# A two-layer decoder with routed experts: the blank fill on ScalarE's queue, whole row pairs for the scatters, and deeper buffers in the block loop

### What is the reference?

```python
x = x + L0_attn(layernorm(x)); x = x + L0_xattn(layernorm(x), ctx); x = x + L0_ffn(layernorm(x))
x = x + L1_attn(layernorm(x)); x = x + L1_xattn(layernorm(x), ctx)
flat = layernorm(x).reshape(-1, 256)
logits = flat @ router_w.T
topk_scores, topk_idx = jax.lax.top_k(logits + router_bias, 2)
topk_scores = jax.nn.softmax(topk_scores, axis=-1)
combine = zeros((N, 16)).at[arange(N)[:, None], topk_idx].add(topk_scores)
hidden = silu(einsum('nd,kde->nke', flat, gate_proj)) * einsum('nd,kde->nke', flat, up_proj)   # experts of width 128
out = einsum('nk,nkd->nd', combine, einsum('nke,ked->nkd', hidden, down_proj))
out = out + (silu(flat @ sh_gate.T) * (flat @ sh_up.T)) @ sh_down.T                           # shared expert, width 256
x = x + out
```

### What was edited?

- The blank fill is issued by ScalarE, once the setup's sigmoids are done, with the partition as the outer dimension and the block as the next one; before, SyncE issued it with the block outside.
- "rows" holds each row twice, each copy with room for its two marks. The rows are stored twice; VectorE makes all marks of a sequence in two operations, and two more DMAs store them (8 bytes a row).
- Three loads (six for the last sequence, into areas of weights no longer needed) bring all 16 tiles with their marks, and GpSimd issues the 16 scatters without waiting in between. ScalarE, GpSimd and VectorE wait for all 16 in the first part of the next trip.
- For the last sequence the ranks are computed behind the third of four shared-expert units instead of the fourth, and VectorE computes the slots ahead of its part of the fourth unit.
- The block loop has eight gather buffers and six result buffers (the fetched expert weights keep three). VectorE no longer copies the destinations: GpSimd uses them where they were gathered, and a gather waits for the scatter of the block that had its buffer.

The core of the diff ("..." marks what is left out):

```diff
-ROW_BUFFERS, GATHERED, HELD = 3, 4, 3
+GATHERED, HELD, FETCHED = 8, 6, 3
...
-            nc.sync.dma_start(small[:, 297:298], io["r_twice"]).then_inc(*up("constants_loaded", by=16))
-            nc.sync.dma_start(io["sorted"].rearrange("(n p two) c -> n p (two c)", p=P, two=2), io["blank"][0:1].broadcast_to([BLOCKS, P, 2 * WIDTH])) \
-                .then_inc(*up("blanked", by=16))
+            nc.sync.dma_start(small[:, 520:520 + 2 * NT], io["r_twice"]).then_inc(*up("constants_loaded", by=16))
 
...
+            blocks_of = io["sorted"].rearrange("(n p two) c -> p n (two c)", p=P, two=2)
+            nc.scalar.dma_start(blocks_of, io["blank"][0].unsqueeze(1).broadcast_to([P, BLOCKS, 2 * WIDTH])).then_inc(*up("blanked", by=16))
...
-                    if a == "own" and n == A.places - 1 and m.trip:
-                        for k in range(ROW_BUFFERS):
-                            act.wait_ge(*at(ROW_SENT[k], "before"))
...
+            if m.trip:
+                act.wait_ge(*at("rows_sent", "before"))
             keys_high(0)
...
+            if m.trip:
+                pool.wait_ge(*at("rows_sent", "before"))
             for k in range(KD):
...
+            if m.trip:
+                dve.wait_ge(*at("rows_sent", "before"))
             queries_low(0)
...
+        marks = small[:, 488:488 + 4 * NT].bitcast(U32).rearrange("p (i two m) -> p i two m", two=2, m=2)
+        destination_base = small[:, 520:520 + 2 * NT].rearrange("p (i two) -> p i two", two=2)
...
-                nc.sync.dma_start(rows_of("rows", b, HT * half, HT * (half + 1)), xn[:, HT * half:HT * (half + 1), :]).then_inc(*up("rows_stored", by=16))
+                kept_rows = io["rows"][b, P * HT * half:P * HT * (half + 1), :, 0:D].rearrange("(i p) two d -> p i two d", p=P)
+                for j in range(2):
+                    nc.sync.dma_start(kept_rows[:, :, j, :], xn[:, HT * half:HT * (half + 1), :]).then_inc(*up("rows_stored", by=16))
...
+            sp.wait_ge(*at("unit_vector", "marked"))
+            for j in range(2):
+                nc.sync.dma_start(io["rows"][b, :, j, D:].rearrange("(i p) m -> p i m", p=P), marks[:, :, j, :].bitcast(F32)).then_inc(*up("marks_stored", by=16))
+            if not more():
+                rows_sync("last", b, last_pairs)
...
-                pool.wait_ge(*at("unit_vector", "choices_kept"))
-                slots_gpsimd("last")
-                rows_gpsimd("last", B - 1, LAST_ROWS)
...
+                if u == 2 and not more():
+                    rank_tensor("last", 6)
                 if u >= 2:
                     down(u - 2)
+            if not more():
+                pe.wait_ge(*at("unit_scalar", "places_copied", "last"))
             down(2)
-            if not more():
-                pe.wait_ge(*at("unit_vector", "multiplied", 2))
...
-            if not more():
-                rank_scalar("last", 0)
...
-                    for k in range(ROW_BUFFERS):
-                        dve.wait_ge(*at(ROW_SENT[k], "before"))
-                nc.vector.tensor_copy(choice_index.rearrange("p (two i) -> p two i", two=2), index[:, :, 0:2].rearrange("p i two -> p two i")) \
-                    .then_inc(*up("unit_vector", "choices_kept"))
+                    dve.wait_ge(*at("rows_sent", "before"))
+                nc.vector.tensor_copy(marks[:, :, :, 0], index[:, :, 0:2])
...
-                for u in range(1, UNITS):
-                    unit(u)
+                unit(1)
+                unit(2)
                 slots_vector("last")
...
+            if tag == "last":
+                dve.wait_ge(*at("unit_vector", "slots_found", tag))
+                for o in (first_choice, second_choice):
+                    ins = nc.vector.tensor_tensor(o, o, places, ALU.mult)
+                own(ins)
+                own(nc.vector.tensor_reduce(slot_numbers, both_choices, AX.X, ALU.add))
+                nc.vector.tensor_copy(slots, slot_numbers).then_inc(*up("unit_vector", "last_slots"))
...
@@ -2228,46 +2240,42 @@
...
-        def rows_sync(tag, b, buffers):
-            sp.wait_ge(*(at_before("rows_stored") if tag == "before" else at("rows_stored")))
-            for n in range(2 * NT):
-                k = n % ROW_BUFFERS
-                if n >= ROW_BUFFERS:
-                    sp.wait_ge(*at(ROW_SENT[k], tag, n - ROW_BUFFERS))
-                nc.sync.dma_start(buffers[k][:, 0:D], io["rows"][b, P * (n // 2):P * (n // 2 + 1), :]).then_inc(*up(ROW_READ[k], tag, n, by=16))
-
-        def rows_gpsimd(tag, b, buffers):
+        near_pairs = [(work[:, at0:at0 + 2 * WIDTH * n].rearrange("p (i c) -> p i c", i=n), i0, n) for at0, i0, n in ((tables.at, 0, 3), (8192, 3, 3), (23808, 6, 2))]
+        flat_resident = lambda name: resident[name].rearrange("p " + " ".join("abc"[:len(resident[name].shape) - 1]) + " -> p (" + " ".join("abc"[:len(resident[name].shape) - 1]) + ")")
+        last_pairs = [(flat_resident(name)[:, 0:2 * WIDTH * n].rearrange("p (i c) -> p i c", i=n), i0, n)
+                      for name, i0, n in (("qkv", 0, 2), ("qkv1", 2, 2), ("kv_geo", 4, 1), ("cos", 5, 1), ("sin", 6, 1), ("pair_spread", 7, 1))]
+
+        def rows_sync(tag, b, pairs):
+            for name in ("rows_stored", "marks_stored"):
+                sp.wait_ge(*(at_before(name) if tag == "before" else at(name)))
+            if tag == "before":
+                sp.wait_ge(*at_before("unit_tensor", "down", UNITS - 1))
+            for view, i0, n in pairs:
+                nc.sync.dma_start(view, io["rows"][b, P * i0:P * (i0 + n)].rearrange("(i p) two c -> p i (two c)", p=P)).then_inc(*up("pairs_read", tag, by=16))
+
+        def rows_gpsimd(tag, b, pairs):
             if tag == "before" and m.trip == 1:
                 pool.wait_ge(*at_setup("blanked"))
-            for n in range(2 * NT):
-                i, j, k = n // 2, n % 2, n % ROW_BUFFERS
-                marks = buffers[k].bitcast(U32)
-                if n >= ROW_BUFFERS:
-                    pool.wait_ge(*at(ROW_SENT[k], tag, n - ROW_BUFFERS))
-                nc.gpsimd.tensor_copy(marks[:, D:D + 1], choice_index[:, NT * j + i:NT * j + i + 1])
-                pool_own(nc.gpsimd.tensor_scalar(marks[:, D + 1:D + 2], twice, float(2 * (T * b + P * i) + j), None, ALU.add))
-                pool.wait_ge(*at(ROW_READ[k], tag, n))
-                nc.gpsimd.indirect_dma_start(out=io["sorted"], out_offset=bass.IndirectOffsetOnAxis(ap=slots[:, NT * j + i:NT * j + i + 1], axis=0),
-                                             in_=buffers[k], in_offset=None, bounds_check=BLOCKS * BLOCK - 1, oob_is_err=False) \
-                    .then_inc(*up(ROW_SENT[k], tag, n, by=16))
-            for k in range(ROW_BUFFERS):
-                m.values[(m.trip, ROW_SENT[k], tag)] = m.count[ROW_SENT[k]]
-
-
-
+            if tag == "last":
+                pool.wait_ge(*at("unit_vector", "last_slots"))
+            pool.wait_ge(*at("pairs_read", tag))
+            for view, i0, n in pairs:
+                for i in range(i0, i0 + n):
+                    for j in range(2):
+                        nc.gpsimd.indirect_dma_start(out=io["sorted"], out_offset=bass.IndirectOffsetOnAxis(ap=slots[:, NT * j + i:NT * j + i + 1], axis=0),
+                                                     in_=view[:, i - i0, WIDTH * j:WIDTH * (j + 1)], in_offset=None, bounds_check=BLOCKS * BLOCK - 1, oob_is_err=False) \
+                            .then_inc(*up("rows_sent", tag, by=16))
...
+        CHUNK_LANDED = PAIR_LANDED
 
...
-                    if s >= HELD:
-                        act.wait_ge(*at("unit_tensor", "block_down", s - HELD))
-                    nc.scalar.copy(fetched[s % HELD], experts[:, bass.ds(number * (3 * D), 3 * D)])
+                    if s >= FETCHED:
+                        act.wait_ge(*at("unit_tensor", "block_down", s - FETCHED))
...
-            for s in range(BLOCKS + 2):
-                if s < BLOCKS:
-                    k = s % HELD
-                    pairs = gathered[s % GATHERED].bitcast(U32).rearrange("p (two c) -> p two c", two=2)
-                    dve.wait_ge(*at(PAIR_LANDED[s % GATHERED], s))
-                    if s >= HELD:
-                        dve.wait_ge(*at(OUT_SENT[k], s - HELD))
-                    nc.vector.tensor_copy(destinations[k], pairs[:, :, D + 1]).then_inc(*up("unit_vector", "destined", s))
...
-                pool.wait_ge(*at("unit_vector", "destined", n))
+                pool.wait_ge(*at(PAIR_LANDED[n % GATHERED], n))
                 pool.wait_ge(*at("unit_vector", "block_out", n))
+                marks_of = gathered[n % GATHERED].bitcast(U32)
                 for j in range(2):
-                    ins = nc.gpsimd.indirect_dma_start(out=io["chosen"], out_offset=bass.IndirectOffsetOnAxis(ap=destinations[n % HELD][:, j:j + 1], axis=0),
...
                                                        in_=block_out[n % HELD][:, D * j:D * (j + 1)], in_offset=None, bounds_check=2 * B * T - 1, oob_is_err=False)
```

(99 more changed lines are left out.)

### Where does the old version spend its time?

How to read it: one execution, slowest core, us unless ns; L and a number is a source line. 1 busy time by engine, 2 the same in 40 slices (tenths; PEclk the granted TensorE clock), 3 DMA queues, 4 the chain that set the end, 5 groups by cost and what they waited for, 6 DMA issues and landing times. The chain is left out here.

```text
span 3576.8 us, 43349 instructions
## 1 busy us (share of the span) xinstructions
PE 2812.9 (79%) x16020; PEld 1432.7 (40%) x16020; DVE 2063.5 (58%) x4125; ACT 1738.5 (49%) x2521; POOL 642.3 (18%) x1136
## 2 busy tenths in 40 slices
PE   6100049999999799999997999999979999994663
PEld 4100024543336445433464445334635443353552
DVE  7000047468857765688576557884865579841214
ACT  3100016565664465656644666566546565762321
POOL 1000012101003421010043220100522211004332
PEclk9555569999999999999998999999989999996886
DMA  4000112202201222022013220210131202123224
GB/s 145 27 27 27 38 38 38 45 1 37 32 19 52 57 39 43 1 36 37 21 51 60 33 41 1 45 28 26 57 58 28 37 11 36 28 83 126 90 84 158
DMA packets 112274, 164.66 MB, mean 46 GB/s; under 512 B 33295, under 2 KB 61438, under 8 KB 111501
## 3 DMA queue, kind: packets, MB, share of 16 engines
q1 hardware_dynamic: 104479, 145.02, 18.2%
q0 software_dynamic: 7584, 16.87, 1.3%
HBM read 67.43 MB, written 44.73 MB: 31 GB/s over the span
## 5 line engine op out<-in xcount | busy, mean ns | idle before, releaser
L823 DVE TENSOR_REDUCE small<-psum 128x1 f32<-128x512 f32 (+6 forms) x1856 | 1128.0, 655 | 657.3 <-PE psum L676 461.8
L783 ACT ACTIVATE work<-psum 128x1024 f32<-128x1024 f32 (+5 forms) x1024 | 917.2, 936 | 409.0 <-PE psum L700 308.1
L670 PE MATMUL psum<-work 96*128 96x512 bf16 (+4 forms) x2688 | 647.3, 310 | 476.0 <-DMA work<-work 450.0
L670 PEld LDWEIGHTS psum<-work 96*128 96x128 bf16 x2688 | 237.9, 98 | 967.1 <-issue 494.8
L700 PE MATMUL psum<-work 99*128 99x512 bf16 (+4 forms) x2048 | 562.6, 358 | 16.2 <-ACT work L783 12.4
L734 PE MATMUL psum<-work 128*32 128x512 f32 (+4 forms) x4480 | 508.4, 525 | 1.6 <-ACT work L783 1.4
L796 ACT COPY work<-psum 48x128 bf16<-48x128 bf16 x96 | 24.4, 254 | 553.8 <-PE psum L751 553.6
L871 POOL CAST small<-small 128x16 bf16<-128x16 f32 x96 | 18.9, 197 | 1365.0 <-DVE small L830 797.8
L700 PEld LDWEIGHTS psum<-work 99*128 99x128 bf16 (+1 forms) x2048 | 177.6, 97 | 199.0 <-ACT work L783 67.8
L839 DVE RECIPROCAL small<-psum 128x16 f32<-128x16 f32 x96 | 24.7, 258 | 271.7 <-PE psum L743 271.7
L734 PEld LDWEIGHTS psum<-work 128*32 128x32 f32 (+1 forms) x4480 | 106.5, 108 | 176.6 <-issue 147.2
(11 more groups left out here) (340 smaller groups left out, 4175.1 us busy)
## 6 DMA issues: line engine op xcount, KB each, us to landing
work<-work SPq DMA_DIRECT2D x640, 96.0 KB, 3.0
sorted<-in_blank SPq DMA_DIRECT2D x1, 12126.0 KB
work<-sorted SPq DMA_DIRECT2D x47, 258.0 KB, 2.6
work<-rows SPq DMA_DIRECT2D x64, 128.0 KB, 2.1
work<-chosen SPq DMA_DIRECT2D x8, 1024.0 KB, 13.5
work<-in_x SPq DMA_DIRECT2D x8, 512.0 KB, 4.5
rows<-xn SPq DMA_DIRECT2D x8, 512.0 KB, 2.9
base<-x SPq DMA_DIRECT2D x6, 512.0 KB, 3.1
```

The lines of the kernel that those rows point to most:

```text
L670: ins = nc.tensor.matmul(dst[:, c * n:(c + 1) * n], A.q_pair[0:ROWS, slot, h, P * i:P * (i + 1)], A.k_of(pair, h)[0:ROWS, s0:s0 + n], star ...
L783: nc.scalar.activation(probs[0:size, n % A.places, :, 0:P * many], banks(2 * (n % 2), 2)[0:size, :, 0:P * many], ACT.Exp, scale=DH ** -0.5 ...
L823: nc.vector.tensor_reduce(tops[:, pair % 2, places[0]:places[-1] + 1:step], src, AX.X, ALU.max) \
```

### How long did it take before?

| | |
|---|---|
| time, median of 3 runs (lowest to highest) | 3579.82 us (3578.93 to 3581.39) |
| the profiled execution: its own time, span of its profile | 3578.02 us, 3576.8 us |
| TensorE matmul busy | 2812.9 us (79%) |
| VectorE busy | 2063.5 us (58%) |
| ScalarE busy | 1738.5 us (49%) |
| GpSimd busy | 642.3 us (18%) |
| mean DMA rate | 46 GB/s |

### What did the forecast say?

SyncE's queue was taken to bound the kernel at the start, and PE to bound the block loop once VectorE's waits went. Sum: 3580 - 390 - 45 - 12 - 77 = 3056 us; predicted 3050 us, between 3015 and 3100 us.

### Did it help?

The edit saved 16.3% of the run time.

The changed kernel takes 2997.1 us (median of 4 runs, 2996.49 to 3002.26); the kernel before, in the same comparison, 3580.27 us. The ratio is 0.8374, with a 95% interval of 0.836 to 0.8389: 583 us less. The profiled execution of the changed kernel has a span of 3001.0 us, 575.8 us less than before.

A forecast was written before the change was run, and what follows sets the result against it.

The forecast's parts named there:

- The main cause, the blank fill: Kernel start: fill on ScalarE's queue, partition by partition, so head copies no longer stand behind it; 385 to 395 us back.
- The fallback for a fill still on one engine: Kernel start, milder failure: the fill stays on one engine and slows the copies, leaving about 3200 us.
- The other way to a slower kernel: Fill holds ScalarE, new scatter waits add some 10 us per trip, loop stays at 5.7 us: about 3605 us; slower 0.02.
- The three trips with early scatters: Later trips: 16 scatters back to back take about 22 us, done before the casts needing GpSimd; 45 us saved.
- The last scatters: Last stage, between experts and blocks: earlier ranks and row pairs in place save 12 us of 52, mark stores taking some back.
- The block loop: 47 blocks, 270 us: PE bounds next, near 4.1 us a block instead of 5.74, taking 193 us and saving 77.
- Six result buffers remove that: Block loop: six result buffers remove VectorE's 203.8 us of waiting for landed results.

### Why the direction was right and the size too small

The forecast was 3050 us, between 3015 and 3100 us; the kernel took 2997.1 us (before: 3580.27 us). The terms of its sum came to 524 us of savings, and the profiled spans show 576.

**The main cause, the blank fill: right in size (390 us forecast, 395.1 us measured), with one of its two reasons wrong.** Two thirds of the gain is the start of the kernel. Before, the fill of 12 MB ran through one DMA engine (6.3% of the time of 16) at 27 GB/s, and the first head copy behind it was held for 287 us at issue and landed later still. With the partition as the outer dimension it goes in 6032 packets and lands in 50 us, ahead of the first copy. The forecast said that on ScalarE's queue the copies would no longer stand behind the fill, and that in its new order it would land early if it spread over the engines; it did not tell the two apart. The runs do: with the fill back on SyncE's queue in the new order the kernel took 3000.96 us, and with the fill on ScalarE's queue in the old order 3342.05 us. The order is the cause; once it is right, the move to another queue adds nothing that the runs show.

The Trainium skill, "DMA: Bandwidth & Descriptors", section "Why a DMA increments its semaphore by 16 and not by 1", says that a transfer goes over the largest number of engines, up to 16, that divides the size of the slowest dimension on both sides. By that rule 47 blocks outside give one engine and 128 partitions sixteen. The traces agree: 6.3% of 16 engines before, and after the change 65.7% of them from 20 to 90 us, which is more than ten engines' time.

**The fallback for a fill still on one engine: right in kind, too mild.** The prediction put a fill on one engine that slows the copies at about 3200 us, with no sum for it, and the kernel with the old order on ScalarE's queue took 3342 us: the copies, on another queue than the fill, took 15.1 us instead of 3.0 while it lasted, and the longest of PE's waits for them was 93.8 us. The other way to a slower kernel, a fill that holds ScalarE, did not come: ScalarE issued it in 0.67 us, and the first head copy was issued at 89.67 us.

The Trainium skill, "DMA: Bandwidth & Descriptors", section "Issuing engines are not separate DMA queues", says that transfers from all issuing engines run on the same 16 DMA engines and interleave. The trace agrees, with those 15.1 us on a queue that the fill did not use.

**The three trips with early scatters: right (45 us forecast, 47.7 us measured), the size in part by luck.** The 16 scatters of a sequence run back to back, 1.29 us from one to the next where nothing disturbs them, take 24 to 26 us (22 forecast), and end 9 to 14 us before GpSimd has the data that it needs for the heads; before, they ran over 52 us and the heads waited for them. The forecast took 45 of some 55 us of waits for copies that it had left for these trips, without a sum. The measured number is read from the two traces; this part was not run alone.

**The last scatters: the term was too small (12 us forecast, 20.2 us measured).** The first scatter comes 18.7 us after the first silu of the shared expert instead of 22.8, and the first gather 21.9 us after the first scatter instead of 38.0. The forecast had no sum for its 12 us; the closer spacing of the 16 scatters alone (1.29 us from one to the next instead of 2.36) is worth 16. That the stores of the marks would take some of the gain back was right: SyncE waited 2.6 us for them before it could load the row pairs, and the last of these loads is what the first scatter waited for. The trace of the kernel with the fill back on SyncE's queue names that load; in the trace of the changed kernel the wait is put down to a VectorE operation, but the slots were ready at 2778.59 us, 2.7 us before the scatter. This part was not run alone either.

**The block loop: this step failed (77 us forecast, 112.6 us measured), and it alone is 36 of the 52 us that the sum was short.** Some 5 of the 36 are only where the piece is cut: the forecast counted the loop from 3271 us on, and the table counts it from the first gather at 3266.16 us. The other 31 are the loop itself, 162 us instead of 193. That VectorE's wait for landed results set the pace was right, and that PE bounds the loop next was right too: where it runs undisturbed PE has no idle time. The cost of a block on PE was wrong: its 182 busy microseconds, 3.87 a block, were taken as work that cannot shrink, and rounded up to 4.1 us. The loop then took 3.45 us a block on average, and where it runs undisturbed PE goes round in 3.02 us. PE of the changed kernel, timeline:

```profile
2867.11 0.60 PE L2316 MATMUL psum<-ident,work 128*128 128x128 f32 x4
2867.54 1.89 PE L2327 MATMUL psum<-work 128*128 128x256 f32 x8
2869.27 1.03 PE L2340 MATMUL psum<-work 128*128 128x256 f32 x4
2870.13 0.60 PE L2316 MATMUL psum<-ident,work 128*128 128x128 f32 x4
```

Each group starts before the end shown for the one ahead of it. The busy time depends on how the loop runs: with three result buffers and VectorE's copy of the destinations put back PE was busy for 184 us at a mean granted clock of 0.87 (a mix of its levels, 1.2 and 2.4 GHz), and without the copy 148 us at 0.95. Windows tell the clock and the overlap of groups apart: the whole loop of the kernel before and one block of it at full clock, then ten blocks of the changed kernel (columns: stretch, its length, busy PE, PEld, DVE, ACT, POOL, then the granted clock as a share of full speed, DMA share, GB/s).

```profile
3266.00:3541.00 275.00, 183.90 (x752) 143.53 (x752) 53.26 (x141) 81.58 (x142) 92.19 (x94) 0.87 0.29 88
3442.40:3448.35 5.95, 3.30 (x16) 2.59 (x16) 1.14 (x5) 1.70 (x3) 1.96 (x2) 1.00 0.24 70
```

```profile
2870.10:2900.36 30.26, 30.26 (x161) 26.71 (x160) 11.11 (x21) 17.01 (x30) 19.46 (x20) 1.00 0.51 156
```

At full clock, but with waits between its groups, a block had PE busy for 3.30 us, which makes 155 us for 47; run without waits it takes 3.02 us, which makes 142. An estimate from these: the old loop spent 29 us more than that (183.9 - 155) at the lower clock and the new one 6 (148.4 - 142), so that of the 35.5 us by which PE's busy time fell some 22 are the clock, and some 13 the overlap of groups that no longer wait. The forecast named the granted clock of 0.87 and made nothing of it in its sum. The other 20 us of the loop (162 - 47 x 3.02) lie at its ends and in one gap at 2857 us, where a gather lands late and PE waits 4.4 us for it; the loads of the kept rows were issued just ahead of it.

**"Six result buffers remove that", the wait for landed results: true, but so does the other half of the edit, VectorE's copy of the destinations left out.** With three buffers and no copy the kernel took 2997.3 us, with six and the copy 2994.2 us, with three and the copy 3113.46 us. The cause was a wait in program order: ahead of its copy for block s VectorE waited for the scatter of block s-3, and the product and the results of the blocks between stood behind that copy, so no result could move meanwhile. One round of it in the kernel before (VectorE's copy, its copy of results, GpSimd's two scatters of them, VectorE's next copy):

```profile
3447.84 0.17 DVE L2364 COPY work<-work 128x2 uint32<-128x2 uint32 x1 [4.81 <-DMA chosen<-work]
...
3448.28 0.68 DVE L2377 COPY work<-psum 128x512 f32<-128x512 f32 x1
...
3449.74 0.98 POOL L2397 DMA_INDIRECT chosen<-work  x1 [3.67 <-DVE work L2377]
...
3451.03 0.98 POOL L2397 DMA_INDIRECT chosen<-work  x1 [0.30 <-issue]
...
3453.57 0.17 DVE L2364 COPY work<-work 128x2 uint32<-128x2 uint32 x1 [4.60 <-DMA chosen<-work]
```

Two and a half microseconds of landing (3451.03 to 3453.57) became a step of 5.7 us. Either cure alone is enough. Without one the eight gather buffers did not help (274 us for the loop with them, 274.8 before); whether either cure needs them was not run.

### What carries over to other kernels?

When one transfer shows a share of the engines of about one sixteenth, look at its outermost dimension before you move it to another queue: here the order was worth 345 us, and the queue, once the order was right, nothing that the runs show. Ask of each wait what stands behind it on the same engine: a small copy that waits for a landing can set the pace of a loop in which the buffers would be enough. And a busy time read from a stage that waits need not be the limit after the wait is gone: here it held a lower clock and gaps between groups, 3.87 us a block against 3.02. Go by the spacing of the same instructions where they run back to back at full clock.

### What did the runs show of the hardware?

One DMA of 12 MB ran at 27 GB/s in packets of 44 KB with 47 as its outer dimension, and with 128 it landed in 50.1 us, 248 GB/s on average, while the last constants were still loading. A transfer with one engine's share (6.1% of 16) delayed copies of 96 KB on a different queue from 3.0 to 15.1 us, and held their issue on SyncE for 10 us at a time. PE's busy time for the same 752 matmuls was 184 us in a loop that waits (mean granted clock 0.87) and 148 us in one that does not (0.95).
